# Graph attention over a masked adjacency matrix: another row deal, another order of the first pair, and a last pair finished block by block

### What does this kernel compute?

```python
hn = maximum(layernorm(x), 0)            # rows, eps 1e-5
h = hn @ W
s1, s2 = h @ a[:128, 0], h @ a[128:, 0]
e = leaky_relu(s1[:, None] + s2[None, :], negative_slope=0.2)
attention = softmax(where(adj > 0, e, -9e15), axis=1)
return x + elu(attention @ h)
```

### What was edited?

- The rows of a block pair are dealt to partitions in another order (`x_tiles`, `out_tiles`, `adj_view`). With it one small matmul (`s_along`) gives both s1 and s2 in 32 rows, one transpose for each quarter (`s_turn`) serves both, and a second matmul (`s2row_along`) gives the s2 row to ACT. The 16 separate s1 transposes are gone. The residual load and the store of a pair are four transfers each, for one before.
- The layer-norm statistics of the next quarter of `x` fill waits of the current quarter; groups 1, 3, 5, ... are normalised by POOL, and DVE takes nine evacuations for five.
- The bound is multiplied into `W` once, by POOL, and no longer into the column factors. The matmul that spreads the maximum of s2 gives its negative, so that the first exponential uses it directly.
- The first edge conversion is cut in two, one half ahead of the s2 maximum. `scaled_factors(0)` goes ahead of `codes(0, 0)`, `scaled_factors(1)` ahead of the first masks. Four low parts are on DVE, for six before; POOL has 28, for 26 before.
- The matmuls of the first pair are in another order in their second half.
- The last pair is finished block by block, and its second block is stored from three engines.

```diff
-    adj_view = adj.rearrange("(n l s e r) (g c) -> g r s n e l c", l=4, s=NS, e=8, r=2, g=NQ)
+    adj_view = adj.rearrange("(n h l e o r) (g c) -> g r h o n e l c", h=2, l=4, e=8, o=2, r=2, g=NQ)
...
-        POOL_GROUPS = (2, 3, 6, 7, 10, 11, 14, 15)
-        DVE_EVACS = (9, 10, 11, 13, 15)
-        LOW_DVE = (0, 9, 11, 13, 14, 15)
+        FINISH_STEPS, HALF_STEPS = 9, 8
+        POOL_GROUPS = (1, 3, 5, 7, 9, 11, 13, 15)
+        DVE_EVACS = (4, 8, 9, 10, 11, 12, 13, 14, 15)
+        LOW_DVE = (0, 8, 14, 15)
...
+            pool.wait_ge(weights_step, 6)
+            pool.tensor_scalar(w_sb[:, :], w_sb[:, :], small[:, 8:9], None, ALU.mult).then_inc(w_bounded, 1)
...
-            act.wait_ge(s2_turned_parts, XP)
+            act.wait_ge(s_turned_parts, XP)
+            act.wait_ge(s2max_ready, 1)
+            act.activation(bexp[:, 0, :], s2_turned, ACT.Exp, bias=small[:, 1:2]).then_inc(bexp_ready, 1)
             act.wait_ge(s2_step, 2)
-            act.activation(bexp[:, 0, :], s2_turned[:, :, 0], ACT.Exp, bias=small[:, 16:17]).then_inc(bexp_ready, 1)
...
-            act.activation(bscaled[:, :, :], bexp[:, :, :], ACT.Copy, scale=small[:, 8:9]).then_inc(bscaled_ready, 1)
+            act.activation(bscaled[:, :, :], bexp[:, :, :], ACT.Copy, scale=FP16_TOP).then_inc(den_scaled, 1)
+            den_highs(0)
+            high_parts(0)
             s2_rows(2)
...
-            s2_rows(3)
-            high_parts(0)
-            den_highs(0)
...
-            for i in range(1, XP):
-                variances(i)
-                inverse_roots(i)
+            variances(1)
+            inverse_roots(1)
+            weights_largest()
+            variances(2)
+            evacuate((4,))
+            inverse_roots(2)
+            variances(3)
+            evacuate((8,))
+            inverse_roots(3)
+            s_turn(0)
             evacuate((9,))
+            first_edges(0, 2, 0)
             evacuate((10,))
-            s2_turn(0)
             evacuate((11,))
-            s1_turn(0)
-            weights_largest()
+            s_turn(1)
+            evacuate((12,))
+            bound()
+            s1_copy((0,))
             evacuate((13,))
-            s2_turn(1)
+            evacuate((14,))
             evacuate((15,))
-            s1_copy((0,))
-            bound()
-            s2_turn(2)
+            s_turn(2)
+            s_turn(3)
+            s2_largest()
             column_means()
-            s2_turn(3)
-            s2_largest()
-            first_edges(0)
             s2_shifts()
+            first_edges(0, 2, 1)
...
+            dve.wait_ge(w_bounded, 1)
+            dve.wait_ge(bexp_ready, 2)
+            scaled_factors(0)
             codes(0, 0)
-            dve.wait_ge(bscaled_ready, 1)
-            scaled_factors(0)
+            scaled_factors(1)
             masks(0, 0, first=True)
-            s1_turn(1)
             low(0)
-            scaled_factors(1)
-            s1_turn(2)
+            s1_copy((1, 2, 3))
             scaled_factors(2)
             first_edges(1)
-            s1_turn(3)
...
+            finish_last(0)
             add_minus(NB - 1, 1)
-            finish(NI - 1)
-            put_result(NI - 1)
+            finish_last(1)
...
-            for first in range(0, G, NT):
...
+            for gr in range(NT, NT + BEHIND):
+                first_half(gr)
+            for gr in range(NT + BEHIND, G):
+                first_products(0, gr)
+                for late in range(2):
+                    first_products(1, 2 * gr - G + late)
```

More of the change, by code:

```diff
@@ L156, in build @@
         stats = early[:, NQ * P + 8 * NB:NQ * P + 14 * NB].rearrange("p (b i) -> p b i", i=6)
-        s1_turned = early[:, NQ * P + 14 * NB:NQ * P + (14 + 8 * XP) * NB].rearrange("p (t a) -> p t a", a=32)
+        s_turned = early[:, NQ * P + 14 * NB:NQ * P + (14 + 8 * XP) * NB].rearrange("p (j a) -> p j a", a=32)
+        s1_turned, s2_turned = s_turned[:, :, 0], s_turned[:, :, 16]
         later = NQ * P + (14 + 8 * XP) * NB
-        w_t, w_sq, colmean_rep, ones = [early[:, later + P * i:later + P * (i + 1)] for i in range(4)]
+        w_t, w_sq, colmean_rep, ones, minus_ident = [early[:, later + P * i:later + P * (i + 1)] for i in range(5)]
         sums = uv_more[:, :, :, :].rearrange("p w k f -> p (w k f)")[:, 0:2 * R]\
             .rearrange("p (i c) -> p i c", c=R)
-        s2_turned = uv_flat[:, 0:2 * NJ * 32].bitcast(f32).rearrange("p (j a) -> p j a", a=32)
         edge_words = [edge[:, h, :].bitcast(u32) for h in range(NH)]
@@ L179, in build @@
         x_started = [sem(f"x_started{g}") for g in range(NQ)]
-        x_landed = {i: sem(f"x_landed{i}") for i in range(1, XP)}
+        x_followed = [sem(f"x_followed{g}") for g in range(NQ)]
+        x_landed = {i: sem(f"x_landed{i}") for i in range(2, XP)}
         w_landed = sem("w_landed")
@@ L215, in build @@
         rstd_ready = sem("rstd_ready")
-        s2_turned_parts = sem("s2_turned_parts")
-        bscaled_ready = sem("bscaled_ready")
+        s_turned_parts = sem("s_turned_parts")
+        w_bounded = sem("w_bounded")
+        den_scaled = sem("den_scaled")
         den_high = sem("den_high")
@@ L273, in load_rows, with load_xres, store_result, store_half @@
                     eng.dma_start(raw_rows[q][32 * g:32 * g + 32, s, :],
-                                  adj_view[g, q // 2, 2 * (q % 2) + s, n, :, :, :]).then_inc(landed, 16)
+                                  adj_view[g, q // 2, q % 2, s, n, :, :, :]).then_inc(landed, 16)
+        def load_xres(eng, n):
+            for s in range(NS):
+                eng.dma_start(xres[32 * s:32 * s + 32, :, :], x_tiles[n, s // 2, s % 2, :, :, :, :])\
+                    .then_inc(xres_landed, 16)
+        def store_result(eng, n):
+            for s in range(NS):
+                eng.dma_start(out_tiles[n, s // 2, s % 2, :, :, :, :], result[32 * s:32 * s + 32, :, :])\
+                    .then_inc(result_stored, 16)
+        def store_half(eng, par, parts, stored):
+            for s in parts:
+                eng.dma_start(out_tiles[NI - 1, s // 2, s % 2, :, :, par, :], result[32 * s:32 * s + 32, par, :])\
+                    .then_inc(stored, 16)
         def load_x(eng, i, quarters, landed):
@@ L346, in _ @@
                 sp.dma_start(a_sb[:, i:i + 1], a[i * F:(i + 1) * F, :]).then_inc(w_landed, 16)
-            for i in range(1, XP):
+            for g in range(NQ):
+                load_x(sp, 1, (g,), x_followed[g])
+            for i in range(2, XP):
                 load_x(sp, i, range(NQ), x_landed[i])
@@ L380, in _ @@
                 for q in range(NQ):
[L381 removed]
+                    pool.tensor_copy(sel[:, g, q, :].rearrange("p (e l) -> p e l", l=4),
+                                     ident[:, 32 * g:32 * g + 32].rearrange("p (l e) -> p e l", l=4))\
+                        .then_inc(ident_ready, 1)
+            pool.tensor_scalar(minus_ident, ident[:, :], -1.0, None, ALU.mult).then_inc(ident_ready, 1)
             for gr in POOL_GROUPS:
@@ L413, in _ @@
                     refill(n, q)
+            pool.wait_ge(result_ready, NI + 1)
+            store_half(pool, 1, (3,), result_stored_pool)
         @block.scalar
@@ L459, in elu_exponential, with last_exponential @@
                 act.activation(yexp[:, :, :], ymin[:, :, :], ACT.Exp).then_inc(elu_exp, 1)
+            def last_exponential(par):
+                act.wait_ge(finish_step, FINISH_STEPS * (NI - 1) + HALF_STEPS * par + 7)
+                act.activation(yexp[:, par, :], ymin[:, par, :], ACT.Exp).then_inc(elu_exp, 1)
             def root(i):
@@ L493, in spread_wa @@
                 act.wait_ge(pe_weights, 3)
-                act.activation(wa_rep[:, :, :], misc_ps[:, 128:130].rearrange("p (i o) -> p i o", o=1)
-                               .to_broadcast([P, 2, 32]), ACT.Copy).then_inc(wa_ready, 1)
+                act.activation(wa_rep[:, 0:32].rearrange("p (i o) -> p i o", i=2),
+                               misc_ps[:, 128:130].rearrange("p (i o) -> p i o", o=1).to_broadcast([P, 2, 16]),
+                               ACT.Copy).then_inc(wa_ready, 1)
+                act.activation(wa_rep[:, 32:64], misc_ps[:, 129:130].to_broadcast([P, 32]), ACT.Copy)\
+                    .then_inc(wa_ready, 1)
             root(0)
             normalise(0)
-            normalise(1)
+            normalise(2)
             spread_wa()
-            root(1)
             evacuate(0)
             evacuate(1)
+            root(1)
+            evacuate(2)
+            evacuate(3)
             normalise(4)
-            evacuate(2)
-            normalise(5)
-            evacuate(3)
+            normalise(6)
             root(2)
-            evacuate(4)
+            evacuate(5)
+            s2_rows(0)
+            evacuate(6)
             normalise(8)
-            evacuate(5)
-            evacuate(6)
-            normalise(9)
+            evacuate(7)
             root(3)
[L515 to L520, removed]
             act.wait_ge(weights_step, 3)
```

(209 more changed lines are left out.)

87 lines of the change are left out of this document (43 added, 44 removed).

### What does the profiler show before the change?

How to read it: one execution, slowest core, us unless ns; L and a number is a source line. 1 busy time by engine, 2 the same in 40 slices (tenths; PEclk the granted TensorE clock), 3 DMA queues, 4 the chain that set the end, 5 groups by cost and what they waited for, 6 DMA issues and landing times.

```text
span 981.0 us, 24297 instructions
## 1 busy us (share of the span) xinstructions
PE 948.7 (97%) x8473; PEld 832.5 (85%) x8597; DVE 870.5 (89%) x1184; ACT 640.3 (65%) x813; POOL 718.9 (73%) x1042
## 2 busy tenths in 40 slices
PE   4889899999999999999999999999999999999997
PEld 3467788888888888888888888888888888888886
DVE  7899988988998898889889988898899888988893
ACT  5987666776666667766666677666666766666670
POOL 5395888768777986877789768777886877778800
PEclk9999999999999999999999999999999999999999
DMA  7445998879888987988898879888977988898820
GB/s 255 181 185 216 353 346 301 292 270 350 296 303 304 341 296 287 332 305 290 309 344 297 294 252 365 300 297 315 342 291 279 317 326 290 298 335 309 303 94 16
DMA packets 92606, 281.44 MB, mean 287 GB/s; under 512 B 48432, under 2 KB 56752, under 8 KB 60848
## 3 DMA queue, kind: packets, MB, share of 16 engines
q0 software_dynamic: 76800, 251.84, 70.4%
q1 hardware_dynamic: 15792, 29.44, 8.2%
HBM read 276.89 MB, written 4.19 MB: 287 GB/s over the span
## 4 chain that ended last, share of the span: by engine, by line
PE 89%; DVE 3%; ACT 3%; POOL 2%; issue 1%; DMA 1%; SPq 0%; DVEq 0%; ACTq 0%
PE acc_plus L1074 45%; PE acc_minus L1075 45%; POOL uv L337 2%; ACT hn L473 1%; DMA uv<-in_x_dram 1%; DVE hn L895 0%; ACT uv L558 0%; DVE edge L772 0%; ACT code L429 0%; ACT uv L480 0%; DVE plus L792 0%; DVE uv L663 0%; SPq L279 0%; DVE code L782 0%; DVE uv L337 0%
## 5 line engine op out<-in xcount | busy, mean ns | idle before, releaser
L1074 PE MATMUL acc_plus<-uv,plus 128*128 128x258 f16 x4096 | 903.5, 273 | 9.6 <-POOL uv L337 6.2
L1075 PE MATMUL acc_minus<-uv,minus 128*128 128x258 f16 x4096 | 903.6, 273 | 0.0
L273 POOL DMA_DIRECT2D raw<-in_adj_dram x960 | 662.3, 710 | 178.7 <-DVE edge L772 134.4
L429 ACT ACTIVATE code<-s2row,s_now 128x1024 int8<-128x1024 f32 x480 | 508.6, 1137 | 63.9 <-DVE plus L792 62.9
L1074 PEld LDWEIGHTS acc_plus<-uv,plus 128*128 128x128 fp8e4 x4096 | 400.9, 98 | 58.2 <-POOL uv L337 8.7
L1075 PEld LDWEIGHTS acc_minus<-uv,minus 128*128 128x128 fp8e4 x4096 | 401.2, 98 | 48.4
L772 DVE TENSOR_SCALAR edge<-raw 128x4096 uint8<-128x4096 int32 x124 | 278.6, 2288 | 9.3 <-issue 9.2
L792 DVE STREAM_TRANSPOSE plus<-code 128x1024 uint32<-128x1024 uint32 x128 | 159.4, 1245 | 56.9 <-PE acc_minus L1075 52.0
L782 DVE SCALAR_TENSOR_TENSOR code<-code,edge 128x1024 uint32<-128x1024 uint32 x128 | 157.2, 1228 | 8.0
L459 ACT ACTIVATE hn<-hn 128x256 f32<-128x256 f32 x32 | 13.4, 417 | 206.9 <-DVE hn L836 206.9
L797 DVE TENSOR_SCALAR minus<-plus 128x1024 uint32<-128x1024 uint32 x128 | 90.4, 706 | 4.4
(11 more groups left out here) (117 smaller groups left out, 286.6 us busy)
## 6 DMA issues: line engine op xcount, KB each, us to landing
raw<-in_adj_dram POOLq DMA_DIRECT2D x960, 256.0 KB, 4.6
raw<-in_adj_dram SPq DMA_DIRECT2D x64, 128.0 KB
raw<-in_adj_dram SPq DMA_DIRECT2D x32, 256.0 KB
uv<-in_x_dram SPq DMA_DIRECT2D x16, 256.0 KB, 5.1
hn<-in_x_dram SPq DMA_DIRECT2D x32, 128.0 KB, 4.0
out_dram<-hn SPq DMA_DIRECT2D x32, 128.0 KB, 4.5
w_sb<-in_L_gnn_W_dram SPq DMA_DIRECT2D x1, 64.0 KB, 3.5
a_sb<-in_L_gnn_a_dram SPq DMA_DIRECT2D x2, 0.5 KB, 3.3
```

What stands on the lines that cost most here:

```text
L273: eng.dma_start(raw_rows[q][32 * g:32 * g + 32, s, :], adj_view[g, q // 2, 2 * (q % 2) + s, n, :, :, :]).then_inc(landed, 16)
L429: act.activation(code[:, slot, s * CC:(s + 1) * CC], s2row[:, h * CC:(h + 1) * CC], ACT.Sign, bias=bias).then_inc(signs_ready, 1)
L1074: pe.matmul(acc_plus[par][:, 0:2 * R], plus8[slot][:, gr % NT, k, :], uv[:, j, 0:2 * R], **ends)
L1075: ins = pe.matmul(acc_minus[par][:, 0:2 * R], minus8[slot][:, gr % NT, k, :], uv[:, j, UW:UW + 2 * R], **ends)
```

### What were the times without the change?

| | |
|---|---|
| median of 3 runs | 982.69 us (982.25 to 982.83) |
| profiled execution, its own time | 982.67 us |
| its span in the profile | 981.0 us |
| busy, share of the span | PE 97%, DVE 89%, POOL 73%, ACT 65% |
| chain that ended last | PE 89%, DVE 3%, ACT 3%, POOL 2% |
| DMA | 281.44 MB, mean 287 GB/s |

### Faster or slower?

The edit hardly moved the run time (+0.36%).

| | before | changed |
|---|---|---|
| median, 8 runs each | 982.76 us | 986.21 us |
| lowest to highest | 982.25 to 983.90 | 982.82 to 990.54 |
| ratio, 95% interval | | 1.0036 (1.0021 to 1.0052) |
| profiled execution, its own time and span | 982.67, 981.0 us | 984.60, 982.9 us |
| last matmul begins | 973.81 us | 973.40 us |

The changed kernel is slower by 0.36%, and its runs spread over 7.7 us where those of the kernel before spread over 1.7 us. The profiled execution is one of its faster ones. Inside the loop nothing moved: from 200 to 900 us PE is busy 700.00 of 700 us in both the earlier trace rows. The differences lie before that, at the start of the loop, and behind the last matmul.

The account below looks back on a forecast made before the run. PE's matmuls were taken to bound the loop and DVE most of the start, so gains could come only before the loop and after its last matmul: 982.7 - 4.2 - 1.0 = 977.5 us, within 973.8 to 981.0 us.

Parts of the forecast that it names:

- 4.2 us gained ahead of the loop: Before the loop, where DVE sets most of the order: all gains less the amounts taken off, 4.2 us saved.
- 1.0 us at the end: After the last matmul, one block left: halved y step and last addition, fallback, minimum and exponential save about 1.0 us.
- four stores on three queues as equal to one: At the end: the store, now four transfers on three queues, was counted as equal, no gain or loss.
- 2 us and at most 0.7 us more: Before the first scaled product: split edge conversion and moved bound scaling, 2 us; better-filled normalisation and matmul order, about 0.7 us.
- fewer turns and low parts on DVE: Before the loop: three later s1 turns leave DVE, 2.7 us; two low parts go to POOL, about 1.3 us.
- what was taken off for the codes and for POOL: Before the loop: 1.2 us off as first codes no longer fill a wait, 1.3 us off for POOL's extra low parts.
- The strongest way to slower: PE waits about 3 us longer for POOL, slower POOL store adds 1 us, DVE gains nothing: 986 us; slower 0.05.

### Why was the prediction wrong?

The forecast was 977.5 us, from 4.2 us gained ahead of the loop and 1.0 us at the end. Measured were 986.2 us, against 982.8 us before.

**The main cause: the gain of the start was lost to DMA contention.** The changed order let DVE read the first adjacency slot of the second pair (a slot is the buffer with one chunk's rows of `adj`) earlier, which is what allows POOL to begin the refills for the third pair: at 90.8 instead of 95.8 us. At that time the separate queue of SP was still bringing the last slot of the second pair. Beside the refills its rate fell from about 1.07 to 0.52 MB in 5 us, and the slot landed at 108.5 us in one execution and at 110.2 us in another, when DVE wanted it at about 104 us. With nothing but the refills held back until that slot was there, the kernel took 982.5 instead of 986.2 us, and its runs spread over 2.7 instead of 7.7 us. These 3.7 us are a difference of medians: in the profiled execution of the changed kernel (984.6 us) PE waited only 1.0 us for masks behind the late slot, in two longer ones, of variants that differ only in the last store or in the matmul order of the first pair, 4.5 and 3.9 us. The Trainium skill's page "DMA: Bandwidth & Descriptors", in the section on queues, rings and completion order, says that each DMA engine goes round robin between the queues that have work, a packet at a time. The halved rate of SP's queue agrees with it; the split was not even, since POOL's queue moved 0.88 MB in the same 5 us.

**The clock made it worse.** In an execution in which the slot came at 110.2 us (986.2 us, with only the last store changed), PE stood still for 4.46 us and then worked at the 1.2 GHz level (granted clock 0.50 from 115 to 120 us), with 20 matmuls where 48 are usual. A slot later by 1.7 us thus moved the last matmul by 3.6 us against the profiled execution of the changed kernel. The fall to 1.2 GHz behind a wait agrees with the Trainium skill's page "TensorE: Matmul & The Clock Gate", in its part on the clock gate, which puts an idle array at 1.2 GHz. The other long execution, with the old matmul order, shows the same: a wait of 3.9 us, a granted clock of 0.50, the last matmul at 977.3 us. This is the likely origin of the wide spread; only the executions that were profiled show it.

**The second cause: the store.** The forecast counted four stores on three queues as equal to one. POOL began its quarter 2.8 us after the result was there, while SP and ACT began at once. With this quarter moved to ACT the kernel took 983.4 instead of 986.2 us. Even then the end needs 3.7 us from the result to the end, for 2.5 us before, where ACT issues two transfers one behind the other, in 2.2 us against 0.6 us for the issue of the single store. The single store put back into the changed kernel was not tried, and why POOL begins so late stays open. The arithmetic behind the last matmul became 0.9 us shorter, as forecast (1.0 us), and the store took it back.

**The step that failed first** was to count DVE's lead as time. The forecast said that DVE sets the order of the start, summed what DVE is relieved of, and never asked whether the rows that DVE reads next would be there. In the kernel before they already came just in time: DVE read the last slot of the second pair at 107.2 us, some 0.2 us late. DVE's lead was nearly of the size forecast, with PE at the second pair 3.5 us earlier where 4.2 us were said, but its terms were not: all 3.5 us were there at the first scaled product, for which the forecast had 2 us and at most 0.7 us more. From there to PE's start on the second pair both kernels take 59.3 us, so fewer turns and low parts on DVE, less what was taken off for the codes and for POOL (net 1.5 us), gave nothing. That the lead came near 4.2 us was luck. In the profiled execution of the changed kernel 0.4 us of it was left at the last matmul: 1.0 us went into waits behind the late slot, and about 1.75 us into a granted clock of 0.81 to 0.84 from 95 to 105 us, a term that the forecast did not have. In the execution profiled with the refills held the same fall was there (0.81 and 0.85).

The strongest way to slower named POOL's extra low parts and a slower POOL store, 986 us in all. That its time was right was luck: the store was part of the cause, but the low parts were not the rest of it: POOL still has all 28 of them in the kernel with both costs removed, which took 979.4 us. There PE's waits for POOL in the first pair sum to 7.7 us, for 6.2 us before.

**What the rest of the change is worth.** With both costs removed it is faster than the kernel before, by 3.2 us (0.9968, 0.9955 to 0.998), 2 us short of the forecast of 5.2 us. PE began the second pair 4.3 us earlier and kept 2.9 us of it at the last matmul, since a refill held back came late in its turn (PE waited 1.3 us), and the end gave nothing, since the split store costs more than the shorter arithmetic brings.

The matmul order of the first pair, the rival for which the falling clock spoke, is not the cause: with the old order put back the kernel took 987.6 us, and the late slot was still waited for.

### What carries over to other kernels?

- An engine that gets ahead also frees buffers earlier. When two queues share the DMA engines, ask what the earlier refill will overtake: here data for the third pair slowed data for the second. Holding the refills until the rows needed sooner had landed gave 3.7 us here, at the price that a refill was then late by 2.4 us for DVE and 1.3 us for PE.
- Before counting the lead of an engine as time, find when its next input lands, even if no named wait for it shows in the profile. The kernel before showed none on this slot, but two conversions in a row took 4.67 instead of 4.50 us there. With the refills held back the slot landed at 102.2 us; with the refills beside it, it came just as DVE wanted it, at 107.2 us. A margin that is gone shows in the length of the reader's row and in the packets of the queue, not in a wait.
- After the last result only issue and landing are left. Splitting a store adds an issue on each queue, and an engine that begins late sets the end; look at each queue's first issue after the release.

### What did the runs show of the hardware that was not expected?

- POOL began its last store 2.8 us after the semaphore's release (977.12 to 979.95 us); in its loop the first refill followed the edge conversion that releases it by 0.7 to 1.0 us (103.72 to 104.42 us, 89.84 to 90.80 us). It had been idle 47 us. The delay was the same 2.83 us in all three profiled executions with this store, also where the last matmul began at 971.9 and at 977.3 us. Why it was late there was not tried.
- SP's queue moved 213 to 218 GB/s at half of the DMA engines' time when alone, with many transfers waiting. With POOL's queue beside it the engines were fully busy but moved only 269 to 280 GB/s from 95 to 105 us, 304 GB/s from 105 to 110 us, and 385 GB/s once SP's rows had landed (110 to 115 us).
